# Value products split by head, an earlier key store and fetch, and summed last tiles in a two-layer kernel

## What was changed

The value product of a pair of key heads, before one product of 128 value columns by 256 probability columns of which half the result is used, becomes one product for each key head, 64 value columns by 128 probability columns, that writes its own half of the output partitions; one copy then takes both. The last store of keys and values is issued by ScalarE instead of SyncE. The third and fourth buffer of `kv_t` change places, so that the third no longer shares space with what the fold needs, and the third request's gathers no longer wait for the fold; the first scores and the third key turn come ahead of the fold's second half, and the copy of the folded weight behind the first exponentials. A quarter of the second-last pair's projection goes ahead of the last logits. The last two tiles of the expert stage gather the rows that the first pass wrote, add them on VectorE and write with a plain scatter.

```diff
@@ -332,7 +332,8 @@
         STAGES = 2
         y_sb = place("y_sb", (P, 2, T))
         stage = place("stage", (P, STAGES, PIECE, E))
-        kv_t += [place(f"kv_t1{b}", (P, NCH, T)) for b in range(2)]
+        kv_t10 = place("kv_t10", (P, NCH, T))
+        kv_t += [place("kv_t11", (P, NCH, T)), kv_t10]
         KVB = len(kv_t)
         qT_hi = place("qT_hi", (P, 2, 2, 2, C), F32R)
         qT_lo = place("qT_lo", (P, 2, 2, 2, C), F32R)
@@ -360,6 +361,7 @@
         y_in += [again(f"y_in{3 + r}", "wo", (P, 2 * T), at=r * 2 * T * 4) for r in range(2)] + [again("y_in5", "stage", (P, 2 * T))]
         assert 2 * T <= STAGES * PIECE * E
         ZB = 4
+        SUMMED = ALL_TILES - 2
         z_sb = [again(f"z_sb{r}", "kv_t10", (P, T), at=r * T * 4) for r in range(2)]
         z_sb += [again(f"z_sb{2 + r}", "qT_hi", (P, T), at=r * T * 4) for r in range(2)]
         assert home["qT_lo"] == home["qT_hi"] + T * 4
@@ -722,8 +724,6 @@
                         store_qkv(j)
                     if last:
                         j = TPG - 1
-                        sp.wait_ge(qk_ready, KEYS_ROTATED)
-                        sp.dma_start(kv_dram[bass.ds(g * GT + j * P, P), :], kv_out[:, j % 2, :]).then_inc(kv_stored[j % 2], 16)
                         sp.wait_ge(qk_ready, QUERIES_ROTATED)
                         sp.dma_start(q_dram[bass.ds(g * GT + j * P, P), :], q_out[:, j % 2, :]).then_inc(q_stored[j % 2], 16)
                     else:
@@ -952,8 +952,10 @@
                         pe.wait_ge(oT_ready, q - 1)
                     v = (G + 2 * gp) * HD
                     for c, rows in enumerate(KCH):
-                        mm = pe.matmul(bk(O_BANKS[q % 2])[:, gp * 2 * P:(gp + 1) * 2 * P], kv_t[q % KVB][0:rows, c, v:v + 2 * HD],
-                                       pT[0:rows, n % 2, c, :, :].rearrange("p g t -> p (g t)"), start=(c == 0), stop=(c == NCH - 1))
+                        for g in range(2):
+                            mm = pe.matmul(bk(O_BANKS[q % 2])[g * HD:(g + 1) * HD, gp * P:(gp + 1) * P],
+                                           kv_t[q % KVB][0:rows, c, v + g * HD:v + (g + 1) * HD],
+                                           pT[0:rows, n % 2, c, g, :], start=(c == 0), stop=(c == NCH - 1))
                     if gp == 1:
                         mm.then_inc(o_ps, 1)
 
@@ -965,12 +967,13 @@
                         mm = pe.matmul(bk(5)[:, 0:E], rows[:, k, :, :].rearrange("p b t -> p (b t)"), wr[:, k, :], start=(k == 0), stop=(k == KT - 1))
                     mm.then_inc(lg_ps, 1)
 
-                def project_o(p):
+                def project_o(p, parts=range(KT)):
 
                     rows = oT if p < PAIRS - 1 else oT_last
-                    for k in range(KT):
+                    for k in parts:
                         mm = pe.matmul(bk(6), rows[:, k, :, :].rearrange("p b t -> p (b t)"), wo[:, k, :], start=(k == 0), stop=(k == KT - 1))
-                    mm.then_inc(y_ps, 1)
+                    if KT - 1 in parts:
+                        mm.then_inc(y_ps, 1)
 
                 def places(p):
 
@@ -1006,13 +1009,12 @@
                 turn_k(0)
                 turn_k(1)
                 score(0)
+                score(1)
+                turn_k(2)
                 fold(2)
                 fold(3).then_inc(fold_ps, 1)
-                score(1)
                 pe.wait_ge(l1_consts, L1_CONSTS - 6)
                 pe.wait_ge(counts_zero, 1)
-                pe.wait_ge(fold_ready, WR_DONE)
-                turn_k(2)
 
                 for n in range(UNITS):
                     p, at = n // 4, n % 4
@@ -1024,6 +1026,8 @@
                         if at == 3 and p >= 1:
                             pe.wait_ge(lg_read, p)
                         turn_k(n + 3)
+                    if n == 2:
+                        pe.wait_ge(fold_ready, WR_DONE)
                     if n >= 1:
                         values(n - 1)
                     if at == 0 and p + 1 < PAIRS:
@@ -1042,8 +1046,10 @@
                 final = PAIRS - 1
                 values(UNITS - 1)
                 places(final - 1)
+                pe.wait_ge(y_ready, final - 1)
+                project_o(final - 1, range(1))
                 logits(final)
-                project_o(final - 1)
+                project_o(final - 1, range(1, KT))
                 places(final)
                 pe.wait_ge(y_ready, final)
                 project_o(final)
@@ -1054,7 +1060,7 @@
                 pe.wait_ge(early_ready, HALVES)
 
                 def turn_rows(i):
-                    pe.wait_ge(rows_in[i % ROWS], 16 * (i // ROWS + 1))
+                    pe.wait_ge(rows_in[i % ROWS], 16 * (i // ROWS + 1) + (16 if i >= SUMMED else 0))
                     if i >= 2:
                         pe.wait_ge(zT_ready, i - 1)
                     for k in range(KT):
@@ -1237,11 +1243,8 @@
                     to = oT if q < B - 2 else oT_last
                     if q == B - 2:
                         act.wait_ge(experts_ready, LATE)
-                    for g in range(2):
-                        rows = slice(g * HD, (g + 1) * HD)
-                        o = act.activation(to[rows, :, q % 2, :].rearrange("p (a h) t -> p a h t", a=2),
-                                           bk(O_BANKS[q % 2])[rows, :].rearrange("p (a g h t) -> p a g h t", a=2, g=2, h=2)[:, :, g, :, :], ACT.Copy)
-                    o.then_inc(oT_ready, 1)
+                    act.activation(to[:, :, q % 2, :].rearrange("p (a h) t -> p a h t", a=2),
+                                   bk(O_BANKS[q % 2])[:, 0:2 * P].rearrange("p (a h t) -> p a h t", a=2, h=2), ACT.Copy).then_inc(oT_ready, 1)
 
                 def y_copy(p):
                     act.wait_ge(y_ps, p + 1)
@@ -1250,17 +1253,19 @@
                     act.activation(y_sb[:, p % 2, :], bk(6), ACT.Copy).then_inc(y_ready, 1)
 
                 qT_copy(0)
+                act.wait_ge(qk_ready, KEYS_ROTATED)
+                act.dma_start(kv_dram[TOK - P:TOK, :], kv_out[:, (TPG - 1) % 2, :]).then_inc(kv_stored[(TPG - 1) % 2], 16)
                 for n in range(KT):
                     act.wait_ge(fold_ps, n + 1)
                     act.activation(woT[:, n, :], bk(4 + n), ACT.Copy).then_inc(fold_ready, 1)
                 act.activation(exp_table[:, :], ident[:, 0:1], ACT.Exp)
                 for n in range(2):
                     kT_copy(n)
-                act.wait_ge(fold_ps, WR_DONE)
-                act.activation(wr[:, :, :], bk(7)[:, 0:KT * E].rearrange("p (k e) -> p k e", e=E), ACT.Copy).then_inc(fold_ready, 1)
                 exponential(0)
                 exponential(1)
                 kT_copy(2)
+                act.wait_ge(fold_ps, WR_DONE)
+                act.activation(wr[:, :, :], bk(7)[:, 0:KT * E].rearrange("p (k e) -> p k e", e=E), ACT.Copy).then_inc(fold_ready, 1)
 
                 for n in range(UNITS):
                     p, at = n // 4, n % 4
@@ -1964,7 +1969,7 @@
                     if i >= ZB:
                         dve.wait_ge(z_stored[i % ZB], 16 * (i // ZB))
                     weight = mine[:, i, 1:2].bitcast(F32)
-                    if i < TILES:
+                    if i < TILES or i >= SUMMED:
                         dve.scalar_tensor_tensor(out=z_sb[i % ZB][:, :], in0=bk(4 + i % 2), scalar=weight,
                                                  in1=y_in[i % ROWS][:, T:2 * T], op0=ALU.mult, op1=ALU.add).then_inc(z_ready, 1)
                     else:
@@ -2074,9 +2079,6 @@
                 for q in range(2):
                     gather_new(pool, q)
                     gather_own(pool, q)
-                pool.wait_ge(fold_ps, WR_DONE)
-                pool.wait_ge(list_filled, 16 * (LIST_ROWS // (P * 32)))
-
                 def list_entry(p, a):
 
                     pool.wait_ge(entry_ready, p + 1)
@@ -2087,6 +2089,11 @@
                 LISTED_BEHIND = 5
                 for q in range(2, B):
                     p, b = q // 2, q % 2
+                    if q == 2:
+                        pool.wait_ge(qk_ready, QUERIES_ROTATED)
+                    if q == 3:
+                        pool.wait_ge(fold_ps, WR_DONE)
+                        pool.wait_ge(list_filled, 16 * (LIST_ROWS // (P * 32)))
                     if q >= KVB:
                         pool.wait_ge(o_ps, q - KVB + 1)
                     pool.sem_inc(taken, 1)
@@ -2117,6 +2124,9 @@
                     else:
                         pool.indirect_dma_start(y_in[i % ROWS][:, 0:T], None, by_half, bass.IndirectOffsetOnAxis(mine[:, i, 2:3], 0),
                                                 bounds_check=2 * TOK - 1, oob_is_err=False).then_inc(rows_in[i % ROWS], 16)
+                    if i >= SUMMED:
+                        pool.indirect_dma_start(y_in[i % ROWS][:, T:2 * T], None, out, bass.IndirectOffsetOnAxis(mine[:, i, 0:1], 0),
+                                                bounds_check=TOK - 1, oob_is_err=False).then_inc(rows_in[i % ROWS], 16)
 
                 def give(i):
```

## What the kernel has to compute

```python
def _L1_cond_ref(x, Wq, Wk, Wv, Wo, ...):          # H, G, HD = 8, 4, 64; WINDOW = 256
    ...
    k_all = k_blocks[block_tables].transpose(0, 2, 1, 3, 4).reshape(Bx, G, -1, HD)
    v_all = v_blocks[block_tables].transpose(0, 2, 1, 3, 4).reshape(Bx, G, -1, HD)
    qg = q.reshape(Bx, G, GSZ, Tx, HD)
    scores = jnp.einsum('bghtd,bgsd->bghts', qg, k_all) * SCALE
    allowed = (kpos[None, None, :] <= pos[:, :, None]) & (kpos[None, None, :] > pos[:, :, None] - WINDOW)
    scores = jnp.where(allowed[:, None, None, :, :], scores, -jnp.inf)
    p = jax.nn.softmax(scores, axis=-1)
    o = jnp.einsum('bghts,bgsd->bghtd', p, v_all).reshape(Bx, H, Tx, HD)
    o = o.transpose(0, 2, 1, 3).reshape(Bx, Tx, H * HD)
    return jnp.einsum('bto,do->btd', o, Wo)

def _L1_ffn_ref(x, gate_w, W, ...):                # 8 experts, TOP_K = 2
    logits = jnp.clip(xt @ gate_w.T, -50.0, 50.0)
    top_w, top_idx = jax.lax.top_k(logits, TOP_K)
    rw = jax.nn.softmax(top_w, axis=-1)
    ...
    out = xt @ W.T + contrib.T                     # W plus a sparse part that the experts mix

x = x + _L0_ffn_ref(_L0_cond_ref(x, ...), ...)
x = x + _L1_ffn_ref(_L1_cond_ref(x, ...), ...)
```

## The kernel as it stood

| what | value |
|---|---|
| time, median of 3 | 946.95 us (944.48 to 947.64) |
| the profiled execution: time, span | 945.23 us, 943.6 us |
| TensorE busy | 874.0 us, 93% of the span |
| VectorE busy | 657.6 us, 70% |
| GpSimd busy | 418.2 us, 44% |
| ScalarE busy | 384.6 us, 41% |
| chain that ended last, by engine | PE 73%, DVE 12%, issue 5%, DMA 5% |

### Its profile

The page is one execution under the profiler, slowest core; times in us unless marked ns, Lnnn a source line. Parts: engine busy times, 40 slices in busy tenths (PEclk is TensorE's granted clock), DMA queues, the critical chain, the costliest instruction groups (busy, mean ns, idle before and its releaser), DMA issues.

```text
span 943.6 us, 15001 instructions
## 1 busy us (share of the span) xinstructions
PE 874.0 (93%) x4053; PEld 626.0 (66%) x4053; DVE 657.6 (70%) x1897; ACT 384.6 (41%) x869; POOL 418.2 (44%) x478
## 2 busy tenths in 40 slices
PE   6699998999899999995899999999999977999994
PEld 5688646874688468744666666666666645888883
DVE  5764589976897699767778888888887772444441
ACT  3422233233222332284556666767766631211110
POOL 3312334444344500003555566556666424666873
PEclk7599999999999999996799999999999997999998
DMA  9645454113301410064333335434343105754772
GB/s 249 242 132 208 157 200 159 3 35 96 99 3 23 127 69 1 18 246 134 97 101 93 100 86 143 118 107 130 108 121 98 41 24 174 212 145 96 131 117 27
DMA packets 66360, 105.44 MB, mean 112 GB/s; under 512 B 29811, under 2 KB 31107, under 8 KB 66158
## 3 DMA queue, kind: packets, MB, share of 16 engines
q0 software_dynamic: 30368, 50.69, 21.3%
q1 hardware_dynamic: 34974, 52.14, 17.0%
q10 hardware_dynamic: 944, 1.74, 0.8%
HBM read 91.63 MB, written 37.49 MB: 137 GB/s over the span
## 4 chain that ended last, share of the span: by engine, by line
PE 73%; DVE 12%; issue 5%; DMA 5%; ACT 2%; SPq 1%; POOL 0%; DVEq 0%; POOLq 0%; ACTq 0%
PE bank L821 14%; PE bank L1071 13%; PE bank L955 11%; PE bank L832 8%; PE bank L972 6%; PE bank L944 5%; PE bank L935 4%; PE bank L854 3%; PE bank L914 3%; PE bank L1061 2%; DMA up_raw<-in_up_t 2%; DVE rot_b L1663 2%; DVE raw L1656 2%; PE bank L965 2%; PE bank L800 1%
## 5 line engine op out<-in xcount | busy, mean ns | idle before, releaser
L558 POOL DMA_INDIRECT kv_t<-kv_dram,own_new x64 | 65.1, 1017 | 136.6 <-DMA kv_dram<-kv_out 107.6
L854 PE MATMUL bank<-wqkv,x1T 128*128 128x512 f32 x256 | 112.1, 593 | 1.3 <-ACT x1T L1135 1.3
L955 PE MATMUL bank<-pT,kv_t 128*128 128x256 f32 (+1 forms) x384 | 112.1, 412 | 0.0
L541 POOL DMA_INDIRECT kv_t<-in_kv_cache,own_cache x64 | 65.2, 1019 | 82.6 <-PE bank L955 54.7
L1123 ACT ACTIVATE silu<-bank,gs 128x512 f32<-128x512 f32 x44 | 30.2, 689 | 154.5 <-PE bank L821 154.5
L1786 DVE CUSTOM_DVE_ANT_0 prob<-bank,mask 128x320 f32<-128x320 f32 x128 | 57.9, 489 | 50.4 <-PE bank L935 47.4
L854 PEld LDWEIGHTS bank<-wqkv,x1T 128*128 128x128 f32 x256 | 47.7, 190 | 57.4 <-issue 57.4
L955 PEld LDWEIGHTS bank<-pT,kv_t 128*128 128x128 f32 (+1 forms) x384 | 62.3, 188 | 28.8 <-issue 21.5
L1300 ACT ACTIVATE zT_hi<-bank 128x512 fp32r<-128x512 f32 x44 | 26.3, 597 | 124.6 <-PE bank L1061 124.6
L821 PE MATMUL bank<-hT_hi,gate_w 128*128 128x512 f32 x176 | 71.3, 405 | 6.2 <-DVE hdn L1567 4.5
L1071 PE MATMUL bank<-experts_hi,zT_hi 128*128 x176 | 74.2, 422 | 0.0
(11 more groups left out here) (338 smaller groups left out, 2018.7 us busy)
## 6 DMA issues: line engine op xcount, KB each, us to landing
table_dram<-wexp POOLq DMA_DIRECT2D x16, 512.0 KB, 2.9
xr<-in_x SPq DMA_DIRECT2D x4, 1024.0 KB, 6.3
yx_dram<-x SPq DMA_DIRECT2D x16, 256.0 KB, 2.1
q_dram<-q_out SPq DMA_DIRECT2D x16, 256.0 KB, 2.1
kv_dram<-kv_out SPq DMA_DIRECT2D x16, 256.0 KB, 2.4
early_stage<-table_dram SPq DMA_DIRECT2D x8, 512.0 KB, 8.0
q_t<-q_dram SPq DMA_DIRECT2D x16, 256.0 KB, 2.7
stage<-table_dram SPq DMA_DIRECT2D x16, 256.0 KB, 3.2
```

Of the source, the lines that this page charges most:

```text
L541: pool.indirect_dma_start(kv_t[q % KVB][:, c, :], None, kv_cache, bass.IndirectOffsetOnAxis(own_cache[:, at:at + 1], 0), bounds_check=POOL ...
L558: pool.indirect_dma_start(kv_t[q % KVB][0:rows, c, :], None, kv_dram, bass.IndirectOffsetOnAxis(own_new[0:rows, at:at + 1], 0), bounds_che ...
L854: mm = pe.matmul(bk(2 * (j % 2) + half), x1T[:, k, j * P:(j + 1) * P], wqkv[:, k, half * T:(half + 1) * T], start=(k == 0), stop=(k == KT ...
L955: mm = pe.matmul(bk(O_BANKS[q % 2])[:, gp * 2 * P:(gp + 1) * 2 * P], kv_t[q % KVB][0:rows, c, v:v + 2 * HD], pT[0:rows, n % 2, c, :, :].re ...
```

## Forecast, written ahead of the run

The prediction took TensorE to set the attention stage's pace, busy 157.33 of 160 us. From 946.95 us it subtracted 18 (value products), 6 (gathers) and 1 (end), about 922 us, range 902 to 946.

## On the chip

Slower: a run takes 1.1% more time than it did.

The changed kernel took 959.11 us (median of 10, 950.14 to 967.53) against 946.62 us (median of 10). Two of the ten runs, 965.78 and 967.53 us, were in a slower state and are left out of the ratio, which is 1.0114 with a 95% interval of 1.0079 to 1.0149: 1.1%, or 11 us, slower, where a clear gain was forecast. The profiled execution took 963.42 us, its span is 961.7 us; it lies in the upper part of the range, so its stages show a loss that is larger than the usual one.

What follows compares the result with a forecast made beforehand.

Steps and rivals of the forecast that it cites:

- Neighbouring products on the two halves of the output partitions run together: Attention value products: six overlapped slots take 0.9 to 1.2 us, saving TensorE about 0.5 us a unit, 32 us in all.
- Of these 32 us, 18 reach the end, since VectorE's room is short: Attention stage: VectorE has only 33 us of room in 160 and its chains take back part, leaving 18 us.
- All durations at the full clock: Attention stage, 600 to 760 us: engines read at the full clock before the change; the sum has no lower-clock term.
- The third request's gathers off the fold: 6 us: Start of the kernel: gathers no longer wait behind the folded weight, start some 8 us earlier, worth about 6 us.
- The earlier key store: under 1 us: Start of the kernel: the earlier store of keys and values is worth under 1 us.
- The plain scatters at the end: 1 us: End of the kernel: plain instead of accumulating scatter, with the projection moved ahead of the last logits, gives about 1 us.
- The strongest way to the other side, halves that run one after another in 2.28 us a unit, 978 us: Attention value products: twelve at 190 ns in turn add 0.6 us a unit, 38 us in all; slower overall given 0.13.

## Review

### Why the prediction was wrong

**The main cause.** The forecast was 922 us, a gain of 25; measured was a loss of 11. The change made TensorE's value products faster, and TensorE's clock fell behind the waits that this opened. TensorE, done earlier with its values, waited about 30 us in all (470 to 780 us) for VectorE's low parts of the keys (`kT_lo`), where it had waited about 6 us before, and the granted clock of the attention stage went from 1.00 to 0.88 (600 to 760 us). With the waits filled by extra, useless products the changed kernel took 937.2 instead of 959.1 us, at a clock of 1.00 from 470 to 740 us: the waits cost about 21 us through the clock, nearly twice the 11 us by which the change is slower. With the full-width value products put back alone it took 946.8 us, as before the change. With VectorE's low keys moved ahead of its normalizations, which cut the waits to about half without any change of the work, it took 921.2 us, with the clock at 0.99 to 1.00.

Intervals between the scores of successive units in one pair of requests show both effects (us, from the starts of the scores in the four profiles; the last interval holds the projection of the pair before):

| kernel | 1st | 2nd | 3rd | 4th | pair |
|---|---|---|---|---|---|
| before | 3.25 | 4.24 | 4.00 | 8.29 | 19.78 |
| changed | 3.27 | 3.65 | 4.00 | 9.73 | 20.65 |
| changed, waits filled | 3.37 | 3.84 | 4.00 | 8.03 | 19.24 |
| changed, low keys first | 3.19 | 3.83 | 3.44 | 7.75 | 18.21 |

Over the 14 pairs that have it, the 4th interval took 116.1 us in all before, 139.9 us with the change and 113.2 us with the waits filled. That is where the time went.

The prediction point by point:

- *Neighbouring products on the two halves of the output partitions run together.* Right. Twelve instructions took 0.96 us where six of double width had taken 1.68: 0.72 us saved in a unit, 46 us over 64, more than the 0.5 us and 32 us forecast. The Trainium skill, page "TensorEngine Tiling (Array Packing)", Key Properties, says that different tiles can load weights and multiply in parallel. The trace fits this, with 80 ns for each of the twelve, where half of the 280 ns of each of the six would be 140; the lighter weight loads, 136 instead of 189 ns by the median, may have a share in it.
- *Of these 32 us, 18 reach the end, since VectorE's room is short.* Too much, and for the wrong reason. I subtracted a share of VectorE's busy time, but what TensorE meets is a chain: score, masking on VectorE, low queries and two normalizations in VectorE's queue, `kT_lo`, next score. The 1st and 3rd unit stand at 3.25 and 4.00 us before the change and at 3.27 and 4.00 after it: there the time saved became waiting, 0.38 us at the end of the 1st and 1.11 us at the end of the 3rd. Only the 2nd interval became shorter in that pair, by 0.59 us. What the change is worth at the full clock is seen in the pair of the changed kernel from 492 to 511 us, which ran at 1.00 throughout: 3.25, 3.77, 4.00 and 8.03 us, 0.73 us below the pair before the change; over 16 pairs this makes, as an estimate, 12 us in place of 18. VectorE, busy for 126.50 of 160 us, was not full; its order was the limit, and one moved line took the 3rd interval to 3.44 us.
- *All durations at the full clock.* This is the step that failed. The clock of 1.00 was read from the profile before and carried over to the changed kernel without a reason, so what a lower clock costs stood in the sum at nothing, and this turned the sign. In eleven of 14 pairs the projection went from 3.61 to 5.30 us or more, and a worse stretch ran at 0.53 from 649 to 660 us. First to last score took 321.8 us instead of 306.4. The Trainium skill, page "TensorE: Matmul & The Clock Gate", Part 1, says that the clock depends on how busy the engine has been lately and has two levels; the trace agrees in part, with waits ahead of each projection that runs at 0.50, but behind the same waits one projection ran at 1.00 and the next, a pair later, mostly at 0.50.
- *The third request's gathers off the fold: 6 us.* Wrong. The gathers started 9.3 us behind the first gather of the new rows instead of 15.1, so 5.7 us earlier and not 8. But from the first key turn to the first value product it took 18.2 us before and 17.0 after, and 17.1 to 18.3 in the three other kernels that start in the same way: 1.2 us at most. The chain that ended last ran over these gathers for 9.4 us, but TensorE had other work in that time and stood still for them for only 0.55 us. The work that it had, at the low clock of the start (0.58 between 440 and 465 us, and 0.50 after the change), is what remained.
- *The earlier key store: under 1 us.* From VectorE's last write of the stored rows to the start of the transfer it took 0.08 us before and 0.09 after, so nothing was gained by the other queue. The transfer took 3.55 instead of 3.92 us.
- *The plain scatters at the end: 1 us.* Right for the tiles: from the first one to the end it took 159.3 us before, 158.3 after, and 158.2 to 158.6 in the three other kernels.
- *The strongest way to the other side, halves that run one after another in 2.28 us a unit, 978 us.* It did not happen: they took 0.96 us. The slowdown came by a way that the prediction did not name, with a time nearer to before.

**What stays open.** Whether it is the sum of the waits or the single long one of 1.11 us ahead of the projection that lets the clock fall: both runs that brought the clock back reduced both, and with the same waits the clock held in one pair and fell in the next. With the full-width products put back the clock also fell once, to 0.50, behind waits of 1.02 and 1.89 us, so the waits do not need products on half of the columns; whether such products make a wait weigh more is not known. Nor was the order with the low keys first tried with the full products, so how much of its 38 us would have been there without the change is not known.

### What to carry to other kernels

When an engine's work is made shorter, ask first which interval between its repeated steps is set by its own work and which by a chain through another engine: the interval in which TensorE already waited 0.38 us did not shrink here, though TensorE was busy for 157 of 160 us. Read the other engine's queue order in front of the value that is waited for before counting on its free share; moving one operation took 38 us off the changed kernel, more than the saved products were worth in the forecast. And where TensorE gets waits that it did not have, price the products behind them at the lower clock too: here most projections ran at it, and that alone turned a gain into a loss.

### What the runs showed of the hardware

A kernel with 512 TensorE instructions more, none of them of use, was 21 us faster than the same kernel without them; its clock stayed at 1.00 from 470 to 740 us. The fall struck the densest work: the projection, eight instructions without a gap, ran for the most part at 0.50 right behind the stretch with the waits, and took 5.31 instead of 3.61 us. With VectorE's low keys first, waits of 0.15 to 0.47 us stood ahead of most scores, 15 us in all, and the clock stayed at 0.99 to 1.00; with the 30 us of waits of the changed kernel it was 0.92 and 0.88. The fall is not the same in every pair: with the same waits ahead, one projection took 3.61 us and the next 5.31.
